# Adding the first mixture's results to the stream: four pieces ahead of the second attention, twelve inside it

**Profiler page.** The page is one execution under the profiler, slowest core; times in us unless marked ns, Lnnn a source line. Parts: engine busy times, 40 slices in busy tenths (PEclk is TensorE's granted clock), DMA queues, the critical chain, the costliest instruction groups (busy, mean ns, idle before and its releaser), DMA issues. The chain is left out here.

```text
span 2145.3 us, 46907 instructions
## 1 busy us (share of the span) xinstructions
PE 1845.6 (86%) x14121; PEld 1699.3 (79%) x14121; DVE 1443.6 (67%) x3714; ACT 1509.4 (70%) x4578; POOL 1146.9 (53%) x1426
## 2 busy tenths in 40 slices
PE   4999999999999999996199998099999999549990
PEld 3899999999999999996189998067777777449990
DVE  4688888887878777775334443657777777537762
ACT  2788888888888888885078886177677776337770
POOL 3443446555454636454535556443466666647774
PEclk7899999999999999999599999599999999669995
DMA  4999980000000000000198774500000000158877
GB/s 120 191 142 162 161 142 15 8 11 12 7 15 4 19 1 18 5 16 16 40 312 260 229 226 125 163 1 1 6 20 21 20 20 21 39 145 256 252 224 235
DMA packets 197901, 197.49 MB, mean 92 GB/s; under 512 B 17886, under 2 KB 168821, under 8 KB 197568
## 3 DMA queue, kind: packets, MB, share of 16 engines
q1 hardware_dynamic: 166272, 152.92, 30.3%
q0 software_dynamic: 17664, 33.88, 4.6%
q10 hardware_dynamic: 13760, 8.20, 1.3%
HBM read 119.68 MB, written 81.28 MB: 94 GB/s over the span
## 5 line engine op out<-in xcount | busy, mean ns | idle before, releaser
L1284 POOL TENSOR_TENSOR a_probs<-a_exps,a_rsums 128x512 f32<-128x512 f32 x256 | 266.2, 1040 | 363.3 <-DVE a_rsums L1168 329.2
L1141 ACT ACTIVATE a_exps<-a_p_scores,a_negmax 128x128 f32<-128x128 f32 x1024 | 364.7, 377 | 6.9 <-DVE a_negmax L1172 6.8
L482 POOL DMA_INDIRECT rows_dram<-a_r_payload,a_r_slots x256 | 256.7, 1003 | 80.1 <-issue 55.4
L1026 PE MATMUL a_p_scores<-a_kvT,a_queries 128*128 128x128 f32 x2048 | 270.4, 275 | 0.0
L1026 PEld LDWEIGHTS a_p_scores<-a_kvT,a_queries 128*128 128x128 f32 x2048 | 251.4, 192 | 0.0
L2139 POOL TENSOR_TENSOR a_key_heads<-a_keys,a_head_mask 128x512 f32<-128x512 f32 x128 | 132.9, 1038 | 184.4 <-PE a_p_scores L1947 171.9
L1177 DVE TENSOR_TENSOR a_probsT_lo<-a_p_probsT,a_probsT_hi 128x512 fp32r<-128x512 f32 x256 | 176.7, 690 | 65.2 <-ACT a_probsT_hi L1126 62.4
L1141 ACT ACTIVATION_READ_ACCUMULATOR a_exps<-a_p_scores,a_negmax 128x1 f32 x1024 | 220.4, 215 | 0.0
L1184 DVE TENSOR_TENSOR a_attended_lo<-a_p_attended,a_attended_hi 128x512 fp32r<-128x512 f32 x256 | 176.5, 690 | 53.6 <-ACT a_attended_hi L1133 53.0
L1706 POOL DMA_INDIRECT pairs_dram<-m0x_result,m0x_targets x142 | 143.7, 1012 | 127.3 <-ACT m0x_result L1649 78.3
L1133 ACT CAST a_attended_hi<-a_p_attended 128x512 fp32r<-128x512 f32 x256 | 151.3, 591 | 82.7 <-PE a_p_attended L985 72.0
(11 more groups left out here) (339 smaller groups left out, 5720.6 us busy)
## 6 DMA issues: line engine op xcount, KB each, us to landing
m0x_weights<-m_weights_dram SPq DMA_DIRECT2D x71, 514.0 KB
rows_dram<-a_blank SPq DMA_DIRECT2D x64, 520.0 KB
m1x_weights<-m_weights_dram SPq DMA_DIRECT2D x71, 384.0 KB, 3.6
m0x_rows<-rows_dram SPq DMA_DIRECT2D x71, 130.0 KB, 2.8
m1x_rows<-rows_dram SPq DMA_DIRECT2D x71, 130.0 KB
m0c_pairs<-pairs_dram SPq DMA_DIRECT2D x32, 256.0 KB, 3.7
m1c_pairs<-pairs_dram SPq DMA_DIRECT2D x32, 256.0 KB, 6.1
x_sb<-in_x_dram SPq DMA_DIRECT2D x8, 512.0 KB, 8.6
```

Of the source, the lines that this page charges most:

```text
L482: pool.indirect_dma_start(out=self.rows_dram, out_offset=bass.IndirectOffsetOnAxis(ap=self.slots(h)[:, t, k:k + 1], axis=0), in_=self.payl ...
L1026: last = nc.tensor.matmul(p_scores[u % 2][:, i, :], queries[:, 4 * half + i, b, :, :], kvT[j][:, b, :, :], start=True, stop=True)
L1141: last = nc.scalar.activation(exps[u % 2][:, i, :], p_scores[u % 2][:, i, :], ACT.Exp, bias=negmax[u % 2][:, i:i + 1], accum_out=sums[u % ...
L1284: nc.gpsimd.tensor_tensor(probs[us % 2][:], exps[us % 2][:], rsums[us % 2][:].unsqueeze(2).broadcast_to([P, 4, P]), ALU.mult).then_inc(pro ...
```

**Timings so far.**

| | us |
|---|---|
| median of 3 runs | 2161.23 (2159.0 to 2163.59) |
| the profiled execution's own time | 2147.04 |
| its span in the profile | 2145.3 |
| PE (TensorE) busy in the span | 1845.6 (86%) |
| ACT (ScalarE) busy | 1509.4 (70%) |
| DVE (VectorE) busy | 1443.6 (67%) |
| POOL (GpSimd) busy | 1146.9 (53%) |

**Reference program.**

```python
x = x + jnp.tanh(g_xattn[0]) * _L0_xattn_ref(ctx_1024, _layernorm(x, axis=-1), ...)
x = x + jnp.tanh(g_ffn[0]) * _L0_ffn_ref(_layernorm(x, axis=-1), ...)       # first mixture, top 2 of 8 experts
x = x + jnp.tanh(g_xattn[1]) * _L1_xattn_ref(_layernorm(x, axis=-1), ctx_1024, ctx_1024, ...)  # second attention
x = x + jnp.tanh(g_ffn[1]) * _L1_ffn_ref(_layernorm(x, axis=-1), ...)       # second mixture
```

**Modification.** The class Combine takes the place of combine_parts, with one method for each step of one piece. Only the first four pieces are added in the setup, and the factors there are made for 16 tiles. Pieces 4 to 15 are added in the loop, two in each of the even groups 0 to 10; their statistics are taken there, the first steps of the factors on VectorE in units 6 and 7, the Newton steps on GpSimd in units 0 to 2 of the next odd group, and the product of mean and factor on VectorE in its unit 4. ScalarE waits for that product before it normalises those tiles. RowFactors, which the first attention used for two kinds of rows, now also takes one kind and a first chunk other than 0. The last mixture's addition does the same work as before.

```diff
 class RowFactors:
-    STEPS = 40
-    def __init__(self, nc, sem, rows, stats, mean, rstd, tmp):
+    def __init__(self, nc, sem, rows, stats, mean, rstd, tmp, first=0):
+        kinds = len(rows)
+        self.nc, self.rows, self.kinds, self.first = nc, rows, slice(0, kinds), first
+        self.steps = 40 if kinds == 2 else 22
...
+    def at(self, c, n):
+        return self.steps * (c - self.first) + n
...
-def combine_parts(nc, stack, new_sem, tag, out_dram, x_sb, stats, out):
+class Combine:
+    RING = 4
...
+    def load(self, sp, g):
+        if g >= self.RING:
+            sp.wait_ge(self.summed, g - self.RING + 1)
+        for k in range(2):
+            sp.dma_start(self.pairs[g % self.RING][:, k, :, :], self.kept[:, k, TT * g:TT * (g + 1), :]).then_inc(self.pairs_in[g % self.RING], 16)
+
+    def sum(self, pool, g):
+        pool.wait_ge(self.pairs_in[g % self.RING], 32 * (g // self.RING + 1))
+        if g >= 2:
+            pool.wait_ge(self.added, g - 1)
+        self.nc.gpsimd.tensor_tensor(self.sums[g % 2][:], self.pairs[g % self.RING][:, 0, :, :], self.pairs[g % self.RING][:, 1, :, :],
+                                     ALU.add).then_inc(self.summed, 1)
+
+    def add(self, vec, g):
+        vec.wait_ge(self.summed, g + 1)
+        self.nc.vector.tensor_tensor(self.tiles(g), self.sums[g % 2][:], self.tiles(g), ALU.add).then_inc(self.added, 1)
...
 def attention_1(...):
+    AHEAD = 4
+    adding = Combine(nc, stack, new_sem, "m0", pairs_dram, x_sb)
+    later_factors = RowFactors(nc, sem, (x_sb,), stats, mean, rstd, tmp, first=AHEAD * TT // RowFactors.CHUNK)
+    recentred = sem("recentred")
...
-        factors_vector, factors_scalar = new_factors(nc, new_sem, "a1", stats, mean, rstd, tmp)
+        factors_vector, factors_scalar = new_factors(nc, new_sem, "a1", stats[:, 0:early, :], mean[:, 0:early], rstd[:, 0:early], tmp[:, :, 0:early])
...
-            add_on_sync(sp)
+            for g in range(AHEAD + adding.RING):
+                adding.load(sp, g)
...
-            add_on_pool(pool)
+            for g in range(AHEAD):
+                adding.sum(pool, g)
...
-            add_on_vector(vec)
+            for g in range(AHEAD):
+                adding.add(vec, g)
+                vec.wait_ge(adding.added, g + 1)
+                for t in range(TT * g, TT * (g + 1)):
+                    last = nc.vector.bn_stats(stats[:, t, :], x_sb[:, t, :])
+                last.then_inc(stats_written, 1)
+            vec.wait_ge(stats_written, AHEAD)
             factors_vector(vec)
-            nc.vector.scalar_tensor_tensor(recentre[:], mean, -1.0, rstd, ALU.mult, ALU.mult)
+            nc.vector.scalar_tensor_tensor(recentre[:, 0:early], mean[:, 0:early], -1.0, rstd[:, 0:early], ALU.mult, ALU.mult)
...
+    def added_at(g):
+        return AHEAD + g if g >= 0 and g % 2 == 0 and AHEAD + g < NM else None
+
+    def factors_at(g):
+        c = (AHEAD + g - 1) * TT // RowFactors.CHUNK
+        return c if g >= 0 and g % 2 == 1 and c * RowFactors.CHUNK < NT else None
...
 # ScalarE, loop
                 if u == 1 and exists(g + 2, NM):
+                    if g + 2 >= AHEAD:
+                        act.wait_ge(recentred, (g + 2 - AHEAD) // 2 + 1)
                     for t in range(TT):
...
+    @block.sync
+    def _(sp):
+        for g in range(AHEAD + adding.RING, NM):
+            adding.load(sp, g)
...
 # GpSimd, loop
+                if added_at(g) is not None and u in (0, 3):
+                    adding.sum(pool, added_at(g) + u // 3)
+                if factors_at(g) is not None and u in (0, 1, 2):
+                    later_factors.newton(nc.gpsimd, pool, factors_at(g), False, u)
...
 # VectorE, loop
+                if added_at(g) is not None:
+                    c = added_at(g)
+                    if u in (1, 4):
+                        adding.add(vec, c + u // 4)
+                    if u in (2, 5):
+                        vec.wait_ge(adding.added, c + u // 5 + 1)
+                        for t in range(TT):
+                            later_factors.tile_stats(vec, c * TT // RowFactors.CHUNK, TT * (u // 5) + t)
+                    if u in (6, 7):
+                        later_factors.moments(vec, c * TT // RowFactors.CHUNK, u - 6)
+                if factors_at(g) is not None and u == 4:
+                    tiles = later_factors.tiles(factors_at(g))
+                    vec.wait_ge(later_factors.chain, later_factors.at(factors_at(g), 22))
+                    nc.vector.scalar_tensor_tensor(recentre[:, tiles], mean[:, tiles], -1.0, rstd[:, tiles], ALU.mult, ALU.mult).then_inc(recentred, 1)
...
+        later_factors.begin(vec)
         over_groups(steps)
```

More of the change, by code:

```diff
@@ L86 @@
     CHUNK = 8
-    STEPS = 40
     GUESS = 1597463007.0
-    def __init__(self, nc, sem, rows, stats, mean, rstd, tmp):
[L91 to L94, removed]
+    def __init__(self, nc, sem, rows, stats, mean, rstd, tmp, first=0):
+        kinds = len(rows)
+        self.nc, self.rows, self.kinds, self.first = nc, rows, slice(0, kinds), first
+        self.steps = 40 if kinds == 2 else 22
+        self.stats = stats.rearrange("p (k t) s -> p k t s", k=kinds)
+        self.mean, self.rstd = (a.rearrange("p (k t) -> p k t", k=kinds) for a in (mean, rstd))
+        width = kinds * self.CHUNK
+        part = [tmp[:, 0, width * i:width * (i + 1)].rearrange("p (k t) -> p k t", k=kinds) for i in range(7)]
         self.gap, self.var, self.arg, self.root, self.minus_half, self.square, self.three_halves = part
@@ L102, in tile_stats @@
         tile = self.CHUNK * c + t
-        for k in range(2):
+        for k in range(len(self.rows)):
             last = self.nc.vector.bn_stats(self.stats[:, k, tile, :], self.rows[k][:, tile, :])
         last.then_inc(self.seen, 1)
+    def at(self, c, n):
+        return self.steps * (c - self.first) + n
     def link(self, queue, c, n, instruction):
         instruction.then_inc(self.chain, 1)
-        queue.wait_ge(self.chain, self.STEPS * c + n)
+        queue.wait_ge(self.chain, self.at(c, n))
     def begin(self, vec):
@@ L117, in moments @@
         if half == 0:
-            vec.wait_ge(self.seen, self.CHUNK * (c + 1))
+            vec.wait_ge(self.seen, self.CHUNK * (c - self.first + 1))
             self.link(vec, c, 1, v.tensor_tensor(mean, m_even, m_odd, ALU.add))
@@ L127, in moments @@
             self.link(vec, c, 8, v.tensor_scalar(self.arg, self.var, EPS, None, ALU.add))
-            self.guess(vec, c, 8, slice(0, 2))
+            self.guess(vec, c, 8, self.kinds)
     def guess(self, vec, c, n, kinds):
@@ L136, in newton @@
     def newton(self, engine, queue, c, again, part):
-        kinds, n = (slice(0, 1), 27) if again else (slice(0, 2), 10)
+        kinds, n = (slice(0, 1), 27) if again else (self.kinds, 10)
         n += 4 * part
@@ L141, in newton @@
         to = self.rstd[:, :, self.tiles(c)] if part == 2 and not again else root
-        queue.wait_ge(self.chain, self.STEPS * c + n)
+        queue.wait_ge(self.chain, self.at(c, n))
         self.link(queue, c, n + 1, engine.tensor_tensor(square, root, root, ALU.mult))
         self.link(queue, c, n + 2, engine.tensor_tensor(square, square, minus_half, ALU.mult))
-        if c == 0 and part == 0 and not again:
+        if c == self.first and part == 0 and not again:
             queue.wait_ge(self.const_done, 1)
@@ L152, in again @@
         arg, var = self.arg[:, 0:1, :], self.var[:, 0:1, :]
-        vec.wait_ge(self.chain, self.STEPS * c + 22)
+        vec.wait_ge(self.chain, self.at(c, 22))
         self.link(vec, c, 23, v.tensor_tensor(arg, once, once, ALU.mult))
@@ L160, in finish @@
         once = self.rstd[:, 0:1, self.tiles(c)]
-        vec.wait_ge(self.chain, self.STEPS * c + 39)
+        vec.wait_ge(self.chain, self.at(c, 39))
         self.link(vec, c, 40, self.nc.vector.tensor_tensor(once, once, self.root[:, 0:1, :], ALU.mult))
@@ L1212, in steps @@
                     if (g + 2) % 4 == 0:
-                        vec.wait_ge(row_factors.chain, RowFactors.STEPS * ((g + 2) // 4 + 1))
+                        vec.wait_ge(row_factors.chain, row_factors.at((g + 2) // 4, 40))
                     for kind, (rows, behind) in enumerate(((ctx_sb, NT), (x_sb, 0))):
@@ L1769, in combine, with __init__ @@
-def combine(nc, stack, new_sem, tag, out_dram, x_sb, stats, out):
-    on_sync, on_pool, on_vector, on_scalar = combine_parts(nc, stack, new_sem, tag, out_dram, x_sb, stats, out)
+    def __init__(self, nc, stack, new_sem, tag, out_dram, x_sb):
+        self.nc, self.x_sb = nc, x_sb
+        self.pairs = [stack.enter_context(nc.sbuf_tensor(f"{tag}c_pairs{i}", [P, 2, TT, D], F32)) for i in range(self.RING)]
+        self.sums = [stack.enter_context(nc.sbuf_tensor(f"{tag}c_sums{i}", [P, TT, D], F32)) for i in range(2)]
+        self.pairs_in = [new_sem(f"{tag}c_pairs_in{i}") for i in range(self.RING)]
+        self.summed, self.added = new_sem(f"{tag}c_summed"), new_sem(f"{tag}c_added")
```

(33 more changed lines are left out.)

**Estimate beforehand.** VectorE was taken to bound the second attention's setup, TensorE the loop. A setup 23.3 us shorter and a loop 13 us longer gave -10.3 us, from 2161.2 to about 2151 us, between 2140 and 2161.

**Outcome.** Run time stayed within half a per cent, up by 0.28%.

| | before | after |
|---|---|---|
| median, us (20 runs each) | 2162.91 | 2168.04 |
| ratio, 95% interval | | 1.0028 (1.0018 to 1.0039) |
| setup's first load of a piece, us from the span's start | 1342.1 | 1359.0 |
| from there to the loop's first context copy, us | 47.4 | 22.9 |
| loop: from the first to the last unit's maxima, us | 429.7 | 456.6 |

The kernel is 0.28% slower; a time of about 2151 us was forecast. The profiled execution of before (2147.04 us) was shorter than all 20 runs (2154.56 us at least), and the two profiled executions already differ by 16.9 us ahead of the setup: in the one of after, GpSimd waited 18.1 us in the first attention for the blank rows to be written. So stages are compared from the setup's first load on. Seen so, the setup gives 24.5 us and the loop takes 26.9 us back.

The account below looks back on a forecast made before the run.

Parts of the forecast that it names:

- The setup gives 23.3 us: Second attention's setup: twelve of 16 pieces leave VectorE's path, 12 x 1.9 = 22.8 us, plus 0.5 us from fewer factors.
- VectorE's work in the even groups costs 2.5 us in each of groups 4, 6, 8 and 10: Loop, units 4 to 7: VectorE has no gap beside the experts' choice; of 4.5 us added, 2.5 are lost, 10 us together.
- Groups 0 and 2 cost 0.5 us each: Loop, first even groups without the choice of experts: VectorE's added work loses only about 0.5 us in each.
- The Newton steps cost 0.3 us in each of six odd groups: Loop, odd groups: GpSimd's steps stand ahead of the next key heads, 0.3 us each; with groups 0 and 2, 3 us.
- The loop's total: Whole loop: 10 us in groups 4, 6, 8 and 10 plus 3 us from groups 0, 2 and the Newton steps, 13 us.
- The strongest way to the other side: Loop: none of VectorE's 39 us is hidden, each delay of its maxima reaches TensorE one unit later; 2177 us.

**Why the prediction was wrong.**

The main cause of the outcome: the work put into the loop cost about 30 us where 13 were expected, more than the 24 us that the shorter setup gave. Measured against the kernel before, the changed kernel with all loop work left out was 1.10% faster; with VectorE's work in the loop, but without the Newton steps (the twelve small GpSimd operations of an odd group that make the factors), it was 0.15% faster; with both it is 0.28% slower. So VectorE's work cost 0.95%, about 20 us in place of 11, and the Newton steps 0.43%, about 9 us in place of 2. These are estimates from the three ratios, whose intervals leave 4 to 6 us either way.

How the Newton steps cost so much: they wait for VectorE's last factor operation, GpSimd stands (7.43 us in group 9 of the loop's groups 0 to 15) and then works without gaps, and VectorE's small operations with two SBUF inputs are held for up to 3.02 us. In the traces groups 7, 9 and 11 grew by 5.2 us each, and with that the gain became a loss.

- **The setup gives 23.3 us: right.** The traces show 24.5 us from the setup's first load to the loop's first context copy, and the changed kernel with all loop work left out was 24 us faster than the kernel before (ratio 0.9890). Nothing of it is lost further on.
- **VectorE's work in the even groups costs 2.5 us in each of groups 4, 6, 8 and 10: a little low.** With the Newton steps left out groups 6, 8 and 10 took 32.4 us, against 29.4 us with nothing in the loop: 3.0 us each, and group 4 took 3.4 us more. In group 8 half of that is time in which TensorE stood; the other half is the same 196 matmuls at a lower granted clock (0.95), busy 29.10 us in place of 27.56.
- **Groups 0 and 2 cost 0.5 us each: too low, a step that failed by its size.** They grew by 2.6 and 2.7 us. The small operations in units 6 and 7 are not hidden there either, though these groups choose no experts: unit 6 of group 0 went from 2.41 to 3.82 us. These two terms were short by 4 us. All six even groups come to 17.7 us in the trace without the Newton steps, which is of the fastest of ten runs, and to about 20 us by the run times, where 11 were expected; where the last 2 to 3 us lie is not shown.
- **The Newton steps cost 0.3 us in each of six odd groups: wrong, and the step whose mechanism failed.** In the traces they cost nothing in groups 1, 3 and 5 and 5.2 us in groups 7, 9 and 11, where GpSimd also sends router rows; by the run times they cost about 9 us in all. Left out, these groups fell from 31.0 to 25.8 us, and the kernel from 0.28% above to 0.15% below the kernel before; moved from units 0 to 2 of the eight units of a group to units 5 to 7, they cost groups 9 and 11 nothing (25.8 us each), and the kernel was 0.12% faster than the one before, which is not clear of noise. The step counted GpSimd's time only as a delay of the key heads. TensorE hardly ever waits for those (0.3 us in the whole loop after). The way to TensorE was another: through VectorE's stretched operations and the heads behind them.
- **The wait between the engines was not in the sum at all.** Put into the kernel before, operations of that size brought 0.15%, 3 us; with a wait for VectorE ahead of the first they brought 0.62%, 12 us, and groups 7, 9 and 11 took 32.1, 31.0 and 31.5 us. The changed kernel with such operations in place of the Newton steps, but without the wait, took 28.6, 27.8 and 28.1 us in these groups, and lay 0.07% below the kernel before, 0.35% below the changed one. By these ratios the wait is worth some 8 to 10 us (an estimate), most of what the Newton steps cost. That VectorE's operations are held because GpSimd has no gaps is read from the timelines.
- **The loop's total: 13 us expected, 26.9 us measured** against the trace before, and 29.8 us against the trace with nothing in the loop (456.6 - 426.8). The run times give the same total. The trace without Newton steps (443.0) would part it into 16.2 us of VectorE's work and 13.6 us of the Newton steps, but it is of an execution 9 us faster than its median; by the run times it is about 20 and 9 us.
- **The strongest way to the other side was a loop longer by VectorE's whole 39 us, 2177 us: the right side, but only in part for this reason.** About 20 us came through; the work itself was less than 39 us (VectorE was busy 29 us longer without the Newton steps than with nothing in the loop), and the rest of the loss came by way of GpSimd.

The Trainium skill says in "SBUF — State Buffer", section "Who interferes with whom", that a VectorE instruction with two SBUF inputs contends with a GpSimd instruction that reads SBUF, and that one with at most one SBUF input, outside some modes, does not. The traces agree: the reduction of the maxima, which reads PSUM, takes 0.69 us before and after, while the router's product of two SBUF tiles goes from 0.17 to 3.02 us. One operation with a single SBUF input was stretched too, 0.98 and 0.96 us in place of 0.17 us with the Newton steps in units 5 to 7; no run tells why.

The Trainium skill says on the same page, in the section "Summary: rules for kernel authors", that of such two the second to issue is blocked until the first finishes. Here the measurement differs: the operation of 3.02 us is longer than any one instruction of GpSimd beside it (1.28 us at most), reaches over a bias addition and a product of key heads that follow each other, and ends in the next gap.

TensorE's clock has a share in the odd groups too. It has two levels, 1.2 and 2.4 GHz, and group 9 ran at a granted mean of 0.90 of the upper one: the same 154 matmuls were busy 27.11 us in place of 23.95. So of the group's 5.2 us, 3.2 us are slower matmuls and 2.0 us time in which TensorE stood. The clock fell twice. In the first window below (length, then the busy time of TensorE, its weight loads, VectorE, ScalarE and GpSimd, then the clock) TensorE is busy only 3.31 of 6 us, as it waits 1.93 us for heads and 0.76 us for the router's mask behind VectorE's full units at the end of group 8; then it is mostly at the lower level:

```profile
1640.61 1.05 PE L1987 MATMUL a_p_heads<-a_values,a_expsT 128*128 128x34 f32 x8 [1.93 <-DVE a_heads L2210]
...
1642.66 0.19 PE L623 MATMUL a_p_turn<-a_r_mask,r_below 128*128 128x64 bf16 x1 [0.76 <-DVE a_r_mask L587]
```

```profile
1638.00:1644.00 6.00, 3.31 (x27) 2.31 (x26) 5.42 (x19) 2.30 (x7) 1.21 (x2) 0.96 0.05 15
```

```profile
1643.00:1649.00 6.00, 5.77 (x24) 4.50 (x22) 5.56 (x20) 1.38 (x3) 1.18 (x5) 0.54 0.00 0
```

The second fall, inside group 9, follows the operation of 3.02 us and the wait behind it:

```profile
1664.00:1666.00 2.00, 0.86 (x5) 0.36 (x3) 1.90 (x5) 0.05 (x1) 1.81 (x3) 1.00 0.03 10
1668.00:1670.00 2.00, 2.00 (x11) 2.00 (x11) 1.56 (x6) 1.07 (x3) 0.00 (x0) 0.50 0.10 33
```

The first fall follows VectorE's added work at the end of group 8, and part of group 9 lies in it; without the Newton steps the clock in group 9 was 1.00 throughout. In the kernel before with operations and wait, where VectorE had no added work, group 9 took 30.99 us at a mean of 0.94: 2.4 us of slower matmuls and 2.8 us of standing.

What stays open: how much of the growth of an odd group belongs to the fall that began in the even group before it, and what the wait for VectorE would cost with no operations behind it.

**What to carry to other kernels.**

Before work is moved into a loop, look not only at how much idle time an engine has there but at what its gaps are for: GpSimd was busy 15.6 of 25.8 us in group 9 before, and the timelines read as if its gaps were what let VectorE's operations on two SBUF tiles through: the operation of 3.02 us ended in one. A wait of GpSimd for a late result of VectorE costs twice, since the work that piles up behind it comes without gaps just when VectorE has its own small operations to do. Small steps for such a hand-over can stand a few units later, where the other engine has few small operations of its own: the same steps in units 5 to 7 gave back about 9 us. And a wait of TensorE can cost more than its length: in group 9 slower matmuls made 3.2 of the 5.2 us.

**What the runs showed of the hardware.**

A VectorE operation of 0.17 us was held for 3.02 us over more than one GpSimd instruction, until GpSimd had a gap of 0.16 us. The addition in the setup, 1.13 us beside a GpSimd sum and 0.67 to 0.68 us without one, looks like the same thing, seen before the change and read there as the price of the addition: in the loop the twelve additions took 0.69 us in the mean. A row that names a duration can hold a wait for another engine.

The chained GpSimd steps of 0.20 us started 0.28 us apart, and a send of router rows right behind four of them began 0.80 us after the last, in place of 0.16 us: a unit with such steps took GpSimd 3.9 us (from the send at 1648.63 to that at 1652.52).
